# Four moves of work between the engines of a two-layer kernel: register load, GpSimd's layer 3, x plus attention, layer 2's numerator

## The edit

TensorE's register load moves from its first instruction to just ahead of the late keep-warm pair. GpSimd's layer-3 product and layer-2 denominator product come early, and its layer-3 sums wait for the first masked-score input instead of for `rm`. x plus attention is accumulated once, in banks 2 and 3; ScalarE copies it out (`x1`) and TensorE adds it back by an identity product. Layer 2's numerator is summed on TensorE in banks 6 and 7 and read there by VectorE. Smaller moves: the two expert sums swap engines, ScalarE makes half of `rm` and both `gbeta`, and VectorE's scale arithmetic moves up.

```diff
 # GpSimd
             pool.wait_ge(s["av_full"], len(GROUPS))
-            pool.wait_ge(s["t_full"], NB)
-            G.memset(vm[:].rearrange("p g e c -> p (g e c)"), 0.0).then_inc(s["vm_cleared"], 1)
-            pool.wait_ge(s["rec"], 2)
-            pool.wait_ge(s["lg_full"], 1)
-            G.tensor_tensor(eu[:, 2, 1], fwds[0][:, 1], rec[:, 2], ALU.mult).then_inc(s["rec_used"], 1)
-            pool.wait_ge(s["rm"], 1)
             pool.wait_ge(s["in_fown"], 16)
             pool.wait_ge(s["euk"], 4)
             G.tensor_tensor(own_eukv[:], own_euk[:], fown[:], ALU.mult).then_inc(s["eukv"], 1)
+            pool.wait_ge(s["rec"], 2)
+            G.tensor_tensor(eu[:, 2, 1], fwds[0][:, 1], rec[:, 2], ALU.mult).then_inc(s["rec_used"], 1)
+            G.memset(vm[:].rearrange("p g e c -> p (g e c)"), 0.0).then_inc(s["vm_cleared"], 1)
+            pool.wait_ge(s["score_full"], 1)
 # ScalarE
-                A.activation(sig[:, 1, k], bk(OUT_BANK[k])[:, 0:T], ACT.Sigmoid).then_inc(s["sig"], 1)
+                A.activation(sig[:, 1, k], bk(SUM_BANK[k])[:, 0:T], ACT.Sigmoid).then_inc(s["sig"], 1)
+            for k in range(NB):
+                A.activation(x1[:, k], bk(SUM_BANK[k])[:, 0:T], ACT.Copy).then_inc(s["x1"], 1)
...
+            act.wait_ge(s["b2s"], 1)
+            act.wait_ge(s["e_full"], 1)
+            A.activation(zF[:, 0], bk(0)[:, 0:T], ACT.Identity, bias=b2s[:]).then_inc(s["experts0"], 1)
             load(SIGMOID_SET)
-            act.wait_ge(s["b2s"], 1)
-            act.wait_ge(s["e_full"], 2)
-            A.activation(zF[:, 1], bk(1)[:, 0:T], ACT.Identity, bias=b2s[:]).then_inc(s["experts1"], 1)
...
+            act.wait_ge(s["r1_full"], 1)
+            for e in range(GH):
+                last = A.activation(rm[:, 1, e], bk(1)[:, 0:OWN], ACT.Identity, scale=col(QUAD_COL + e), bias=0.0)
+            last.then_inc(s["rm_odd"], 1)
             act.wait_ge(s["k1_full"], 1)
...
                 A.activation(rstd2[:, kb], rstd[:, kb], ACT.Square).then_inc(s["rstd_squared"], 1)
+                if kb == 0:
+                    act.wait_ge(s["gate_terms"], 1)
+                    for k in range(NB):
+                        A.activation(gbeta[:, k], gated_g[:, k], ACT.Identity, scale=col(BETA_COL + k),
+                                     bias=0.0).then_inc(s["gbeta"], 1)
 # TensorE
-            pe.wait_ge(s["in_offset"], 16)
-            own = pe.value_load(offset[0:1, 0:1], min_val=0, max_val=OWN)
             pe.wait_ge(s["still"], 1)
             keep_warm(13)
...
-            def again(k):
-                for o in range(NB):
-                    mm(bk(2 + o)[:, 0:T], mat("o0")[:, k, o * P:(o + 1) * P], zT[:, k], start=(k == 0), stop=False)
-
-            again(0)
 ... (the logits matmuls, which stay)
-            again(1)
+            def second_num(k):
+                dst = bk(NUM_BANK[k])[:, 0:T]
+                mm(dst, ident, eu[:, 2, 0, k], start=True, stop=False)
+                mm(dst, ident, fwds[0][:, 0, k], start=False, stop=False)
+                mm(dst, ident, bwds[0][:, 0, k], start=False, stop=True).then_inc(s["num_sum2"], 1)
+
+            pe.wait_ge(s["eukv"], 3)
+            pe.wait_ge(s["num_scans2"], 1)
+            second_num(0)
             pe.wait_ge(s["lgr"], 1)
             mm(bk(1)[:, 0:E], const("ones"), lgr[:], start=True, stop=True).then_inc(s["logit_full"], 1)
-            for o in range(NB):
+            second_num(1)
+            def third(o):
+                pe.wait_ge(s["x1"], o + 1)
+                mm(bk(SUM_BANK[o])[:, 0:T], ident, x1[:, o], start=True, stop=False)
                 for k in range(NB):
-                    mm(bk(2 + o)[:, 0:T], mat("w3")[:, k, o * P:(o + 1) * P], z1[:, k], start=False, stop=False)
-                mm(bk(2 + o)[:, 0:T], ident, x[:, o], start=False, stop=False)
-                if o == 0:
-                    ... (place, after the wait for hot)
+                    mm(bk(SUM_BANK[o])[:, 0:T], mat("w3")[:, k, o * P:(o + 1) * P], z1[:, k], start=False, stop=False)
+            third(0)
+            ... (place, after the wait for hot)
+            third(1)
...
+            pe.wait_ge(s["in_offset"], 16)
+            own = pe.value_load(offset[0:1, 0:1], min_val=0, max_val=OWN)
             keep_warm(2, 4)
 # VectorE
-            scans(2, 0, False)
+            scan(2, 0, False, 0)
...
             def num_times(k):
-                return step(V.tensor_tensor(eu[:, 2, 0, k], eu[:, 2, 0, k], rec[:, 2, k], ALU.mult))
+                dve.wait_ge(s["num_sum2"], k + 1)
+                V.tensor_tensor(eu[:, 2, 0, k], bk(NUM_BANK[k])[:, 0:T], rec[:, 2, k], ALU.mult).then_inc(s["num2"], 1)
...
-            num_back = step(scans(2, 0, True))
+            scan(2, 0, False, 1)
+            scans(2, 0, True).then_inc(s["num_scans2"], 1)
...
-            after(num_back)
-            both = step(V.tensor_tensor(fwds[0][:, 0], fwds[0][:, 0], bwds[0][:, 0], ALU.add))
+            dve.wait_ge(s["rec"], 2)
+            for k in range(NB):
+                num_times(k)
...
-            link(V.tensor_tensor(eu[:, 2, 0], eu[:, 2, 0], fwds[0][:, 0], ALU.add))
-            dve.wait_ge(s["rec"], 2)
-            num_times(0)
-            num2 = num_times(1)
...
-            dve.wait_ge(s["e_full"], 1)
-            V.tensor_scalar(zF[:, 0], bk(0)[:, 0:T], b2s[:], None, ALU.add).then_inc(s["experts0"], 1)
+            dve.wait_ge(s["e_full"], 2)
+            V.tensor_scalar(zF[:, 1], bk(1)[:, 0:T], b2s[:], None, ALU.add).then_inc(s["experts1"], 1)
 ... (then the quotients and the backward scans of layer 3's denominator, which stay)
-            for k in range(NB):
-                V.tensor_tensor(rm[:, k], outer(bk(k)[:, 0:OWN], GH), inner(col(QUAD_COL, GH), OWN),
-                                ALU.mult).then_inc(s["rm"], 1)
+            V.tensor_tensor(rm[:, 0], outer(bk(0)[:, 0:OWN], GH), inner(col(QUAD_COL, GH), OWN),
+                            ALU.mult).then_inc(s["rm"], 1)
```

More of the change, by code:

```diff
@@ L90 @@
 OUT_BANK = [6, 7]
+SUM_BANK = [2, 3]
+NUM_BANK = [6, 7]
 SCANS_DONE = {(1, 1): 1, (1, 0): 2, (3, 1): 3, (3, 0): 4}
@@ L170, in build @@
         zF = rec[:, 0]
-        x2 = xc
+        x1 = x2 = xc
         def reuse(buffer, at, pattern, **dims):
@@ L203, in build @@
         rstd2 = reuse(eu, 2 * M, "p (k t) -> p k t", n=M, k=NB)
-        yn, yr, gbeta, ggamma = (reuse(eu, n * M, "p (k t) -> p k t", n=M, k=NB) for n in range(3, 7))
+        yn, yr, gbeta, gated_g = (reuse(eu, n * M, "p (k t) -> p k t", n=M, k=NB) for n in range(3, 7))
         rat3 = reuse(sig, 1 * M, "p (k t) -> p k t", n=M, k=NB)
@@ L712, in _ @@
             for o in range(NB):
-                mm(bk(OUT_BANK[o])[:, 0:T], ident, x[:, o], start=True, stop=False)
+                mm(bk(SUM_BANK[o])[:, 0:T], ident, x[:, o], start=True, stop=False)
             turn_back(0)
@@ L719, in _ @@
                 for o in range(NB):
-                    last = mm(bk(OUT_BANK[o])[:, 0:T], mat("o0")[:, k, o * P:(o + 1) * P], zT[:, k],
+                    last = mm(bk(SUM_BANK[o])[:, 0:T], mat("o0")[:, k, o * P:(o + 1) * P], zT[:, k],
                               start=False, stop=(k == NB - 1))
@@ L741, in _ @@
             last.then_inc(s["lg_full"], 1)
-            again(1)
+            def second_num(k):
[6 more added lines that the diff above has]
+            second_num(0)
             pe.wait_ge(s["lgr"], 1)
             mm(bk(1)[:, 0:E], const("ones"), lgr[:], start=True, stop=True).then_inc(s["logit_full"], 1)
-            for o in range(NB):
+            second_num(1)
+            def third(o):
+                pe.wait_ge(s["x1"], o + 1)
+                mm(bk(SUM_BANK[o])[:, 0:T], ident, x1[:, o], start=True, stop=False)
                 for k in range(NB):
-                    mm(bk(2 + o)[:, 0:T], mat("w3")[:, k, o * P:(o + 1) * P], z1[:, k], start=False, stop=False)
-                mm(bk(2 + o)[:, 0:T], ident, x[:, o], start=False, stop=False)
-                if o == 0:
[L752 to L756, removed]
+                    mm(bk(SUM_BANK[o])[:, 0:T], mat("w3")[:, k, o * P:(o + 1) * P], z1[:, k], start=False, stop=False)
+            third(0)
+            pe.wait_ge(s["in_expert"], 16)
+            pe.wait_ge(s["in_consts"], 16)
+            pe.wait_ge(s["hot"], 1)
+            mm(bk(1)[:, 64:64 + TOPK * EB], const("place"), hot[:].rearrange("p k c -> p (k c)"), start=True,
+               stop=True).then_inc(s["chosen_full"], 1)
+            third(1)
             pe.wait_ge(s["bd1"], 1)
             for kb in range(NB):
+                if kb == 1:
+                    pe.wait_ge(s["num2"], NB)
                 for k in range(TOPK):
@@ L804, in rwkv_scores @@
             def rwkv_scores(kb):
-                pe.wait_ge(s["rm"], kb + 1)
                 if kb == 0:
+                    pe.wait_ge(s["rm"], 1)
                     pe.wait_ge(s["kown"], 1)
                     pe.wait_ge(s["gel"], 4)
-                    pe.wait_ge(s["rdec"], 1)
+                    pe.wait_ge(s["rdec"], NB)
```

(34 more changed lines are left out.)

## The program it belongs to

```python
# per batch item, T = C = 256; cond is a gated bidirectional scan of f (fside)
# cond(r): ek = exp(min(f,30)); num = scan(ek*f) + scan_back(ek*f) - ek*f + exp(u+f)*f ; den likewise without *f
#          sigmoid(r) * num / max(den, 1e-8) * gain         (decay and u differ in each of four calls: layers 0 to 3)
z0 = cond(x, w0, u0)
x1 = x + attention(z0)                                      # 16 heads, causal softmax, Wo
z1 = cond(x1, w1, u1)
logits = z1.reshape(-1) @ switch_w.T                        # router: top 2 of 8 experts
x2 = x1 + (z1 + gate-weighted sum of 2 experts(z1)) @ w3.T + b3
z2 = cond(x2, w2, u2)
x3 = x2 + rwkv(z2)                                          # 32 heads, decayed scores, group norm, gate, Wo
out = x3 + fp8_linear(cond(x3, w3, u3))
```

## The kernel as it stood

| what | value |
|---|---|
| median of 3 runs | 87.3 us (87.24 to 87.56) |
| the profiled execution's own time | 87.48 us |
| its span, slowest core | 85.7 us (cores 84.3 to 85.7) |
| mean granted TensorE clock of that core | 0.983 |
| busy: TensorE / VectorE / ScalarE / GpSimd | 68.8 / 71.7 / 49.9 / 24.0 us |
| chain that ended last, by engine | TensorE 42%, VectorE 34%, ScalarE 9%, issue 6%, DMA 3% |

### One profiled run, no edit

The page is one execution under the profiler, slowest core; times in us unless marked ns, Lnnn a source line. Parts: engine busy times, 40 slices in busy tenths (PEclk is TensorE's granted clock), DMA queues, the critical chain, the costliest instruction groups (busy, mean ns, idle before and its releaser), DMA issues.

```text
span 85.6 us, 1648 instructions; the slowest of 8 cores (84.3 to 85.7 us)
## 1 busy us (share of the span) xinstructions
PE 68.8 (80%) x598; PEld 47.8 (56%) x599; DVE 71.7 (84%) x178; ACT 49.9 (58%) x114; POOL 24.0 (28%) x32
## 2 busy tenths in 40 slices
PE   0059998689999879999899997989799978978020
PEld 0023486458575436456767575857697866767010
DVE  0089929999995998999895999998999999976990
ACT  0555107659999996998859907593411183169200
POOL 7100000000079999990030050000028203900000
PEclk9999999999999999999999999999999999999975
DMA  0679899999860000009999900000000000000001
GB/s 11 178 148 161 244 284 325 343 322 313 291 264 22 0 0 0 0 0 161 188 211 214 211 12 0 0 0 0 0 0 0 0 0 8 0 4 0 0 0 61
DMA packets 2457, 8.50 MB, mean 99 GB/s; under 512 B 530, under 2 KB 1298, under 8 KB 1938
## 3 DMA queue, kind: packets, MB, share of 16 engines
q1 hardware_dynamic: 1872, 6.17, 24.7%
q0 software_dynamic: 288, 2.10, 12.7%
q10 hardware_dynamic: 290, 0.14, 0.6%
HBM read 8.27 MB, written 0.13 MB: 98 GB/s over the span
## 4 chain that ended last, share of the span: by engine, by line
PE 42%; DVE 34%; ACT 9%; issue 6%; DMA 3%; ACTq 1%; DVEq 1%
PE bank L580 7%; ACT probs L463 4%; PE bank L573 4%; PE bank L616 4%; DVE zaug L1166 4%; DMA offset<-in_offset 3%; DVE row_max L1022 3%; PE bank L567 3%; PE bank L851 2%; PE bank L720 2%; PE bank L649 2%; PE bank L688 2%; PE bank L737 2%; DVE fwd_odd L922 2%; PE bank L771 2%
## 5 line engine op out<-in xcount | busy, mean ns | idle before, releaser
L413 ACT ACTIVATE wmask<-consts,numbers 128x128 f32<-128x128 f32 x32 | 9.9, 392 | 0.8 <-DVE numbers L993 0.8
L580 PE MATMUL bank<-still 128*128 128x512 bf16 x14 | 6.1, 612 | 5.2 <-DMA offset<-in_offset 5.2
L407 ACT ACT_TABLE_LOAD x6 | 7.7, 1283 | 2.3 <-issue 2.2
L328 POOL TENSOR_TENSOR eu<-eu,fk 128x512 f32<-128x512 f32 x2 | 2.9, 1456 | 21.5 <-DVE bwd_odd L920 21.5
L567 PE MATMUL bank<-consts_bf 128*128 128x512 bf16 x24 | 6.7, 381 | 0.6 <-DVE q_heads L1029 0.4
L580 PEld LDWEIGHTS bank<-still 128*128 128x128 bf16 x15 | 2.0, 139 | 8.3 <-issue 8.2
L922 DVE TENSOR_TENSOR_SCAN fwd_even<-numbers,seq 128x256 f32<-128x256 f32 x8 | 6.4, 821 | 0.0
L463 ACT ACTIVATE probs<-bank 128x1024 f32<-128x1024 f32 x6 | 5.8, 1020 | 0.8 <-PE bank L573 0.8
L922 DVE TENSOR_TENSOR_SCAN fwd_odd<-numbers,seq 128x256 f32<-128x256 f32 (+1 forms) x8 | 5.6, 731 | 0.0
L920 DVE TENSOR_TENSOR_SCAN bwd_even<-seq,numbers 128x255 f32<-128x255 f32 x8 | 5.2, 669 | 0.0
L920 DVE TENSOR_TENSOR_SCAN bwd_odd<-seq,numbers 128x255 f32<-128x255 f32 (+1 forms) x8 | 5.1, 664 | 0.0
(11 more groups left out here) (242 smaller groups left out, 187.9 us busy)
## 6 DMA issues: line engine op xcount, KB each, us to landing
switch<-in_switch SPq DMA_DIRECT2D x1, 2048.0 KB, 15.8
wmask<-in_own POOLq DMA_DIRECT2D x2, 1024.0 KB, 11.3
weights<-in_weights SPq DMA_DIRECT2D x1, 1280.0 KB, 17.5
weights<-in_weights SPq DMA_DIRECT2D x1, 768.0 KB, 7.8
weights<-in_weights SPq DMA_DIRECT2D x1, 512.0 KB, 10.4
consts<-in_consts SPq DMA_DIRECT2D x1, 405.5 KB, 8.4
fk<-in_fside SPq DMA_DIRECT2D x1, 256.0 KB, 3.3
x<-in_x SPq DMA_DIRECT2D x1, 256.0 KB, 3.0
```

Of the source, the lines that this page charges most:

```text
L407: A.add_instruction(mybir.InstLoadActFuncSet(name=nc.get_next_instruction_name(), act_func_set_id=which))
L413: A.activation(wmask[:, h], const("negd"), ACT.Exp, scale=lam[:, h:h + 1]).then_inc(s["wmask"], 1)
L580: mm(bk(at), still[:, 0:P], still[:], start=True, stop=True)
```

## Measured

The edit saved 2.5% of the run time.

| | before | after |
|---|---|---|
| median | 87.28 us (87.21 to 87.56, 5 runs) | 85.23 us (85.12 to 87.41, 5 runs) |
| ratio, after to before | | 0.975 (95% interval 0.9725 to 0.9775) |
| profiled execution, its slowest core | 87.48 us, span 85.7 | 86.75 us, span 85.0 |
| core 7 of that execution | span 85.7, issues its output at 83.56 us | span 83.4, issues its output at 81.28 us |
| busy, slowest core: TensorE / VectorE / ScalarE / GpSimd | 68.8 / 71.7 / 49.9 / 24.0 us | 70.8 / 68.3 / 51.9 / 23.9 us |

The account below looks back on a forecast made before the run. The time was taken to be set by a chain passing between TensorE and VectorE, touched in four stretches: -1.8 + 0.5 - 1.1 + 0.3 = -2.1, so 85.2 us, range 84.0 to 86.8.

Parts of the forecast that it names:

- The start, -1.8 us: Layer-0 sums: warming starts near 1 us instead of after the offset transfer, so VectorE's 1.79 us idle goes: -1.8 us.
- Router and experts, +0.5 us: Logits to layer-3 scans: TensorE's swapped products add 0.9 and it becomes the limit; VectorE awaits the second expert sum: +0.5 us.
- Token mixing, -1.1 us: Up to the masked scores: GpSimd waiting for the scores gives back 1.05, ScalarE takes half of `rm`: -1.1 us.
- The end, +0.3 us: Second norm: two `gbeta` operations ahead of the second square cost 0.55, moved scale arithmetic returns about 0.25: +0.3 us.
- The way to a slower kernel, 89.5 us: TensorE slow again after idling: 3.3 us of projections double, sums before them cost 1 more: 89.5 us; slower given 0.08.
- The few tenths for the load at its late place: Register load, now ahead of the late keep-warm pair, could cost some tenths of a us more.

## Afterwards

### Why the prediction was right: the start pays for most, and the other parts nearly cancel

The forecast was 85.2 us, the time is 85.23. The main cause is the register load's late place. TensorE no longer waits 5.12 us for the offset's transfer before its 13 warming matmuls. They used to end at 10.84 us, when VectorE's first scans had long been ready, and VectorE waited 1.79 us in front of the first denominator (core 7, as all times below where no other core is named). Now TensorE keeps up with the scans and this wait is gone. The load's move alone, on the kernel before, gave a ratio of 0.9813 (85.81 us); everything else without it gave 0.9964 (86.88 us).

An earlier rise of TensorE's pace is not the cause. In the profiled execution of the changed kernel the 13 warming matmuls took 4.26 to 4.32 us on four cores and 5.50 to 5.73 on three others, and the second half of z0 started at 15.40 to 15.82 on the four and at 15.32 to 15.78 on the three.

Point by point, with what each step said:

- *The start, -1.8 us.* The mechanism held and the term was too small for this core: the second half of z0 came 2.11 us earlier (17.91 to 15.80). The step counted only the first wait. The first denominator came 1.77 us earlier, and the second, for which VectorE had waited once more, now follows it after 0.91 us instead of 1.22. The gain reached z1 undiminished: 28.59 us from z0 to z1's gate in both kernels. The wait differs from core to core, though: in before the first one was 0.53 to 1.79 us. The time is that of the slowest core, and with the load's move alone it fell by 1.5 us (87.30 to 85.81).
- *Router and experts, +0.5 us.* Right in kind, +0.67 in size. TensorE runs from the logits to the end of the experts with hardly a gap, and the experts' second product starts 0.78 us later than the gain at the start would put it (55.68 to 54.35). The sigmoids behind it make up for 0.53 of that, which fits the swap of the two expert sums, as ScalarE now makes the first one; the swap was not run by itself. Then VectorE's scans, which stand behind a wait of 1.65 us for the second expert sum, end last and cost 0.42. With the numerator back on VectorE z2's gate came 1.17 us earlier within the kernel, and the time was 84.75 us. Taking work off VectorE here was a loss: its additions had filled waits.
- *Token mixing, -1.1 us.* Right in kind, -1.30 in size. A mix reads two SBUF tensors. Two take 0.61 us alone, and with GpSimd released early again one pair took 1.56 us and the kernel 86.15 us, 0.92 more than with the change. The masked product, which reads one tensor in PSUM and one in SBUF, takes 1.22 us beside the same GpSimd sum and 1.21 without it. The Trainium skill's page "SBUF — State Buffer", section "Who interferes with whom", says that a VectorE instruction with two SBUF inputs contends with a GpSimd instruction that reads SBUF, and that one with at most one such input, outside the two-port modes, does not. The traces agree for GpSimd's sums, with 1.56 against 0.60 us for the mixes and 1.22 us beside GpSimd for the masked product. They do not agree for GpSimd's maximum, which reads one SBUF tensor: a pair of mixes that ran wholly beside it took 0.62 us. The remaining 0.3 to 0.4 us fit what ScalarE's half of `rm` takes off VectorE (1.28 to 0.68 us for `rm`, less a split `rdec`); that half was not run by itself.
- *The end, +0.3 us.* The two parts that the step named come to +0.28. The two `gbeta` operations ahead of the second square cost 0.51, where 0.55 was said; with them on VectorE, which had 0.90 us idle there, the kernel took 84.77 us. The scale arithmetic in an earlier wait gave 0.23, where 0.25 was said. A further 0.18 on core 7 comes from the last four matmuls, which took 0.58 instead of 0.40 us. It is not shown to be an effect of the change, as both values occur in both kernels: four cores of before took 0.48 to 0.58, and two of after took 0.40.
- *The way to a slower kernel, 89.5 us.* It named TensorE's slow pace after idling, and it was too strong. The first half of that path did happen: on core 4 of the profiled execution of the changed kernel the clock granted was 1.00 while the warming ran and 0.50 from 9.7 to 13 us, after a stretch in which TensorE was busy for 1.19 of 2.80 us. The sums ran at half pace and VectorE waited 1.46 us. With only 4 warming matmuls and the load at the start one core waited 1.35 us in the same way, and the kernel took 85.92 us. The second half did not: the projections were at full pace on all these cores. Whether the change makes such a core more frequent is open. The few tenths for the load at its late place did not come either: from z2's gate to the first product behind it there are 0.74 us in both kernels (60.10 to 60.84, 58.66 to 59.40).

That the sum came out so near is luck, because its misses were of both signs: 0.3 too little gain at the start and 0.2 at the mixing, 0.17 too little loss at the router, and the 0.18 of the last matmuls. In the trace of core 7 the sum is -2.28 us, in the medians -2.05.

### What to carry to other kernels

Look at what stands ahead of warming matmuls in TensorE's program: here the warming started behind a late transfer and ended 4 us after the first scan was ready. Read a wait on every core before pricing it, as the slowest core sets the time. Move work to the engine that waits in that stretch and not to the one that is less busy over the whole span; here VectorE's additions had filled waits, and the two operations given to ScalarE stood ahead of its critical square. Run GpSimd's SBUF sums beside VectorE work that reads PSUM.

### What the runs showed of the hardware

- The 13 warming matmuls took 5.72 us before and 4.30 after on core 7, and 4.83 to 5.73 and 4.26 to 5.73 over the eight cores. On core 7 of after the weight loads were 0.43 us apart up to 3.63 us, and from 3.94 us five followed within 0.96; on core 7 of before the pace did not change until the first sums. When the pace rises differs from core to core in one execution.
- The profile's clock column does not show that first slow pace. On core 2 of the kernel with 4 warming matmuls the float32 products were 0.86 us apart in this stretch, twice the usual 0.43, and the granted clock (third number from the right) is 1.00. On core 4 of after the same 0.86 us came with 0.50 in that column, the 1.2 GHz level.

```profile
9.00:11.00 2.00, 1.89 (x5) 1.51 (x5) 2.00 (x6) 0.35 (x3) 0.00 (x0) 1.00 0.89 207
```

- At the end the column does show it: on core 7 of after the clock granted is 0.50 after 2.66 us in which TensorE did nothing, and the last four matmuls took 0.58 us. Idle time alone does not decide it. Core 2 of after took 0.40 us for them behind 2.65 us idle, and in before core 7 had 0.97 from 80 to 83 us and took 0.40 behind 2.89 us idle.

```profile
80.00:83.00 3.00, 0.53 (x4) 0.26 (x4) 1.01 (x4) 0.00 (x0) 0.00 (x0) 0.50 0.13 44
```

- GpSimd's early denominator product lengthens VectorE work with two SBUF inputs here too: the pair of layer-1 quotients took 1.01 us beside it, and 0.75 before. It cost nothing, because VectorE waits for the sigmoid behind it.
